# A GRU update written as z*h - (z-1)*n, its product z*h on GpSimd

## What was changed

Before, VectorE makes `h - n`, `(t+1) * (h-n)` and `0.5 * that + n` after n is there, where t is the tanh form of the gate z. After, ScalarE turns t into z with one more pass before its tanh for n, GpSimd multiplies z by h ahead of the low half of the same step, and VectorE makes `(z-1) * n` and subtracts it from z*h.

```diff
@@ ScalarE, step_of
                 for piece in late:
                     piece()
+                act.wait_ge(sem["z_ready"], steps + n + 2)
+                nc.scalar.activation(gz[k][:], gz[k][:], ACT.Identity, bias=halves[:, 0:1], scale=0.5).then_inc(sem["update_ready"], 1)
                 act.wait_ge(sem["pre_ready"], steps + n + 2)
                 nc.scalar.activation(gn[k][:], pre[k][:], ACT.Tanh, bias=bih[:, 2:3]).then_inc(sem["n_ready"], 1)
@@ GpSimd
+            def kept_part(steps, new, n):
+
+                s, k = n % QUADS, n % 2
+                pool.wait_ge(sem["update_ready"], steps + n + 1)
+                pool.wait_ge(sem["h_new"], new + n + 1)
+                nc.gpsimd.tensor_tensor(zd[k][:], gz[k][:], h[s][:], ALU.mult).then_inc(sem["zh_ready"], 1)
 ...
                 for k in range(STEPS):
+                    kept_part(r * STEPS, r * PRODUCED, k)
                     if k < STEPS - QUADS:
                         low_half(r * STEPS + (QUADS + k), k % QUADS)
                     for piece in beside[k]:
                         piece()
@@ VectorE, step_of
+                dve.wait_ge(sem["update_ready"], steps + n + 1)
                 dve.wait_ge(sem["n_ready"], steps + n + 1)
-                nc.vector.tensor_tensor(hd[k][:], h[s][:], gn[k][:], ALU.subtract).then_inc(sem["hd_ready"], 1)
+                nc.vector.scalar_tensor_tensor(hd[k][:], gz[k][:], 1.0, gn[k][:], ALU.subtract, ALU.mult).then_inc(sem["hd_ready"], 1)
                 dve.wait_ge(sem["hd_ready"], steps + n + 1)
-                dve.wait_ge(sem["z_ready"], steps + n + 2)
-                nc.vector.scalar_tensor_tensor(zd[k][:], gz[k][:], 1.0, hd[k][:], ALU.add, ALU.mult).then_inc(sem["zd_ready"], 1)
-                dve.wait_ge(sem["zd_ready"], steps + n + 1)
-                nc.vector.scalar_tensor_tensor(h[s][:], zd[k][:], 0.5, gn[k][:], ALU.mult, ALU.add).then_inc(sem["h_new"], 1)
+                dve.wait_ge(sem["zh_ready"], steps + n + 1)
+                nc.vector.tensor_tensor(h[s][:], zd[k][:], hd[k][:], ALU.subtract).then_inc(sem["h_new"], 1)
```

## What the kernel has to compute

```python
def _gru_cell(m, h, w_ih, w_hh, b_ih, b_hh):
    gi = m @ w_ih.T + b_ih
    gh = h @ w_hh.T + b_hh
    i_r, i_z, i_n = jnp.split(gi, 3, axis=-1)
    h_r, h_z, h_n = jnp.split(gh, 3, axis=-1)
    r = jax.nn.sigmoid(i_r + h_r)
    z = jax.nn.sigmoid(i_z + h_z)
    n = jnp.tanh(i_n + r * h_n)
    return (1.0 - z) * n + z * h
# layer 0:
A = (adj != 0).astype(x.dtype)
h = x
for l in range(5):
    m = jnp.einsum('bnd,de->bne', h, weight[l])
    agg = jnp.einsum('bij,bid->bjd', A, m)
    h = _gru_cell(agg, h, w_ih, w_hh, b_ih, b_hh)
# the stack:
h = jnp.maximum(_layernorm(x), 0.0); x = x + layer_0(h)   # gated network, above
h = jnp.maximum(_layernorm(x), 0.0); x = x + layer_1(h)   # gated mix of two linear maps, elu
h = jnp.maximum(_layernorm(x), 0.0); x = x + layer_2(h)   # five groups of nodes, two convolutions each
h = jnp.maximum(_layernorm(x), 0.0); x = x + layer_3(h)   # one graph convolution, relu
```

## The kernel as it stood

| what | value |
|---|---|
| time, median of 3 | 839.31 us |
| span of the profiled execution | 836.6 us |
| PE busy | 724.0 us (87%) |
| DVE busy | 674.1 us (81%) |
| ACT busy | 518.8 us (62%) |
| POOL busy | 327.3 us (39%) |
| chain that ended last | PE 43%; DVE 40%; ACT 8%; issue 6%; POOL 2% |
| busy tenths of PE in 40 slices | 3999898867999998886699999886899999887666 |
| busy tenths of POOL in 40 slices | 5114616332435624533414642733243442543520 |

### Its profile

How to read it: one execution, slowest core, us unless ns; L and a number is a source line. 1 busy time by engine, 2 the same in 40 slices (tenths; PEclk the granted TensorE clock), 3 DMA queues, 4 the chain that set the end, 5 groups by cost and what they waited for, 6 DMA issues and landing times.

```text
span 836.6 us, 13293 instructions
## 1 busy us (share of the span) xinstructions
PE 724.0 (87%) x4363; PEld 620.4 (74%) x4363; DVE 674.1 (81%) x1595; ACT 518.8 (62%) x1079; POOL 327.3 (39%) x429
## 2 busy tenths in 40 slices
PE   3999898867999998886699999886899999887666
PEld 2688686756888887685688888675788888777546
DVE  5799988894799998894669999889479889889362
ACT  4576666575578666465457867556567755656542
POOL 5114616332435624533414642733243442543520
PEclk9999999996999999995889999998799999999579
DMA  5512001000100002100200001200000000200001
GB/s 143 130 42 61 0 15 39 1 1 1 51 2 0 2 26 79 50 2 0 54 1 2 1 1 39 66 1 1 1 1 1 1 1 26 76 1 1 1 1 50
DMA packets 45824, 20.36 MB, mean 24 GB/s; under 512 B 8824, under 2 KB 45752, under 8 KB 45752
## 3 DMA queue, kind: packets, MB, share of 16 engines
q1 hardware_dynamic: 45752, 19.47, 8.7%
HBM read 15.27 MB, written 4.19 MB: 23 GB/s over the span
## 4 chain that ended last, share of the span: by engine, by line
PE 43%; DVE 40%; ACT 8%; issue 6%; POOL 2%; DMA 1%; DVEq 0%; SPq 0%
PE quad_bank L358 6%; PE quad_bank L356 6%; PE quad_bank L357 6%; DVE rh L1033 5%; PE bank L350 5%; DVE zd L1045 4%; DVE hd L1042 4%; DVE pre L1037 4%; ACT gn L680 3%; DVE stats L944 3%; ACT xn L629 3%; DVE h L1047 3%; DVE g_lo L1022 3%; PE bank L344 2%; PE quad_bank L587 2%
## 5 line engine op out<-in xcount | busy, mean ns | idle before, releaser
L856 POOL TENSOR_TENSOR h_lo<-h,h_hi 128x512 fp32r<-128x512 f32 x80 | 108.0, 1352 | 339.3 <-DVE h_hi L1018 339.3
L629 ACT ACTIVATE xn<-x_res,shift,rstd 128x128 f32<-128x128 f32 (+1 forms) x192 | 80.2, 484 | 41.3 <-POOL shift L846 40.8
L356 PE MATMUL quad_bank<-h_hi,whh_hi 128*128 128x512 f32 x240 | 103.9, 433 | 0.0
L356 PE MATMUL quad_bank<-g_hi,wc_hi 128*128 128x512 f32 x240 | 102.6, 427 | 1.3 <-DVE pre L1037 0.7
L680 ACT ACTIVATE gn<-pre,bih 128x512 f32<-128x512 f32 x80 | 57.8, 722 | 72.9 <-DVE pre L1037 72.4
L357 PE MATMUL quad_bank<-h_hi,whh_lo 128*128 128x512 f32 x240 | 96.9, 404 | 0.0
L358 PE MATMUL quad_bank<-h_lo,whh_hi 128*128 128x512 f32 x240 | 96.9, 404 | 0.0
L358 PE MATMUL quad_bank<-g_lo,wc_hi 128*128 128x512 f32 x240 | 95.5, 398 | 0.0
L357 PE MATMUL quad_bank<-g_hi,wc_lo 128*128 128x512 f32 x240 | 95.0, 396 | 0.0
L350 PEld LDWEIGHTS bank<-edge,hn 128*128 128x128 f32 x640 | 83.8, 195 | 12.5 <-DVE g_lo L1022 6.2
L350 PE MATMUL bank<-edge,hn 128*128 128x128 f32 x640 | 86.4, 279 | 5.2 <-DVE g_lo L1022 4.5
(11 more groups left out here) (153 smaller groups left out, 1752.9 us busy)
## 6 DMA issues: line engine op xcount, KB each, us to landing
x_in<-in_x SPq DMA_DIRECT2D x8, 512.0 KB, 5.0
adj_in<-in_adj SPq DMA_DIRECT2D x8, 512.0 KB, 4.8
x_res<-in_x SPq DMA_DIRECT2D x8, 512.0 KB, 5.7
out_x<-x_res SPq DMA_DIRECT2D x16, 256.0 KB, 2.3
w_sb<-in_L_gnn_W SPq DMA_DIRECT2D x1, 640.0 KB, 5.2
w_sb<-in_L_gnn_W SPq DMA_DIRECT2D x5, 128.0 KB, 4.9
rows<-in_adj SPq DMA_DIRECT2D x32, 0.6 KB
adjTI<-in_L_gnn_weight SPq DMA_DIRECT2D x1, 320.0 KB, 5.7
```

The source lines that it names most:

```text
L356: nc.tensor.matmul(dst[:], w_hi, m_hi, start=start, stop=False)
L629: last = nc.scalar.activation(dst[0:parts, j, :], src[0:parts, b, :], ACT.Relu, bias=shift[i][0:parts, b:b + 1], scale=rstd[i][0:parts, b: ...
L856: nc.gpsimd.tensor_tensor(h_lo[s][:], h[s][:], h_hi[s][:].bitcast(f32), ALU.subtract).then_inc(sem["h_lo_new"], 1)
```

## Expected

TensorE bounds most of the first fifteen steps, VectorE those from about 15. Four rounds losing about 4 us (16 us), less 8 us gained, net about 7 us slower: 846 us, range 834 to 860.

## On the chip

Slower: a run takes 0.77% more time than it did.

The changed kernel takes 845.87 us (median of 4, 844.77 to 846.87) against 839.68 us for the kernel before on the same chip: ratio 1.0077, interval 1.0061 to 1.0093. It is slower by 0.8%, some 6 us.

What follows compares the result with a forecast made beforehand.

Steps and rivals of the forecast that it cites:

- Late product in steps 16 and 17: GpSimd's product queues behind four adjacency operations; new state some 2 us later in step 16, 4 us in step 17.
- Steps 2 to 8: Also steps 18, 19: a normalisation's powers, 1.07 us and three small operations, precede the product and eat the 0.7 us saved.
- TensorE has no idle time in the first fifteen steps, a shorter VectorE row buys nothing: Most of a round's first fifteen steps: TensorE carries all 7.76 us between state turns, so shortening VectorE's row gains nothing.
- ScalarE's pass "mostly fits": ScalarE's new pass, about 0.7 us a step, mostly fits its idle time ahead of n, 0.9 us a step.
- the gain at 2 us a round and at the steps from 15 on: VectorE carries the chain from about step 15; 0.7 us gained in some three steps of each round, 8 us.

## Afterwards

### Why the prediction was right in its number and partly wrong in its steps

**The outcome and its cause.** Forecast were 846 us and a slower kernel; measured were 845.87 us against 839.68 us. The main cause is that the new state now waits for a 1.34 us product on GpSimd, which runs in order behind GpSimd's other work: with the product moved to VectorE's idle time, and all else of the change kept, the kernel takes 822.1 us, 2.0% less than before the change. The place of the product costs about 24 us; what the rest of the change gains, some 17 us, is eaten by it.

**Late product in steps 16 and 17: right for step 16, wrong for step 17.** I put the new states of these steps 2 and 4 us late, 4 us a round, because four adjacency operations stand ahead of each product. Step 16 came out as forecast: the four operations take 5.4 us, VectorE waits 3.5 us for the product, and the state is 2.0 us later than at the start of the step (done at 543.34 us against 537.99 us, in a step that began 3.3 us late). Step 17 added nothing. I had counted product, low half and adjacency work, 8 to 9.5 us on GpSimd between two products; but the low half is made in steps 0 to 15 only, and the products of steps 16 and 17 start 6.9 us apart (540.31 and 547.25 us), within the 7.5 us of a step before. So the loss here was 2 us a round and not 4. The wait of 3.5 us costs no more than that because the kernel before was already slow in this place: its three operations took 1.19, 1.64 and 1.41 us in step 16 instead of 0.69 us each, beside the same GpSimd work. With the adjacency work spread over four steps the kernel took 840.0 us, 5.9 us less.

**Steps 2 to 8: the loss was mis-sized.** I took the powers ahead of the product, small operations of a normalisation on GpSimd, to eat just the 0.7 us saved. They did more. Product 1.3 us, VectorE's rest 1.8 us, low half 1.3 us and powers 2.1 us close a ring of 6.5 us a step (products start at 449.71 and 456.21 us), where a step before took 6.1 us; in step 6, where two sets of powers stand in line, VectorE waits 2.75 us, and in steps 8 and 10, behind longer powers for the degrees, 1.4 and 1.3 us. By step 7 a round of the middle two has lost 3.2 us. With the product cut to 8 of its 512 columns at the same place the kernel takes 817.9 us; its third round loses nothing on balance up to step 11, though VectorE still waits 9.3 us for GpSimd in all.

**"TensorE has no idle time in the first fifteen steps, a shorter VectorE row buys nothing": true up to step 10, wrong after it.** I read TensorE's load off one stretch with steps of 7.76 us and carried it over to steps 11 to 15. Up to step 10 it holds: with the product on VectorE, or cut to 8 columns, the third round has gained nothing by step 11. In steps 11 to 15 a step lasted mostly 6.42 us and VectorE set it, idle for only 0.2 us; after the change they last mostly 5.76 us. The changed kernel wins 2.9 us there, and the two kernels just named, which had nothing to recover, win 2.2 and 2.4 us. Over steps 11 to 19 of that round they gain 3.9 and 4.3 us. I had put the gain at 2 us a round and at the steps from 15 on. So without a product in the way the row is worth twice what I gave it, and from step 16 on the product took it.

**ScalarE's pass "mostly fits": right in most steps, but I counted nothing for it.** Alone in the kernel before, it brings the time to 843.7 us, 5.0 us more. Its profile shows 1.5 us of this before the first pass, beside a granted clock of 0.72 against 1.00; the rest comes as 0.3 to 0.6 us in a few steps of each round. No run shows how much of it is left beside the other parts of the change.

**What was left out altogether.** VectorE's `(z-1)*n` reads two tiles of SBUF and so does GpSimd's product, and they do not run together: where they overlap, VectorE ends 0.54 to 0.64 us after the product, however early it began, and its mean length rises from 740 ns to 1134 ns. The Trainium skill, page "SBUF — State Buffer", section "SBUF: two separate sides", says that the port pair shared by VectorE and GpSimd "is an **exclusive lock**, not a bandwidth split"; for a VectorE operation with two SBUF inputs against a GpSimd operation that reads SBUF the later one then waits for the whole of the earlier. The rows agree. In part this only shows the lateness of the product at another place, since the new state needs both results. But it also keeps `(z-1)*n` from being done meanwhile: where that was over early, the new state started 0.1 us after the product (step 16), and in the ring 0.6 us after it. The difference, 0.5 us a step, is an estimate of the lock's own price; without it the ring would be 6.0 us, no longer than a step before. No run separates this from the length of the product.

So the number came out by luck, of errors that cancelled: 4 us a round of loss at steps 16 and 17 where 2 us were lost, no net loss in steps 2 to 8 where 3.2 us went in the middle rounds, no gain in steps 11 to 15 where some 3 us came back, and nothing for ScalarE's pass.

### What to carry to other kernels

Before moving an operation to an idle engine, draw its new queue: what stands ahead of it there, and whether its result feeds, through other engines, the next entry of the same queue. Here a product of 1.34 us on an engine that was busy 39% of the time cost more than one of 0.70 us on an engine that was busy 81% of the time, since the latter had a gap at the right place, the wait for n. Shortening the row after the late input is worth it (2% here), if what is taken out of the row goes into the wait ahead of that input on the same engine.

### What the runs showed of the hardware

- A VectorE operation with two SBUF inputs, 0.69 us long alone, made next to no headway while GpSimd's 128x512 product ran: in 57 of 80 steps it ended 0.54 to 0.64 us after the product, with lengths from 0.69 to 1.79 us. It holds the other way round too: in four steps of the changed kernel the product started 0.06 to 0.16 us after the VectorE operation, and took 1.67 to 1.78 us instead of 1.28 us.
- A VectorE operation held up in this way ended 0.28 us sooner than one that waited for the product's semaphore and then started (0.55 against 0.83 us after the product's end). Over the kernel the explicit wait cost 15 us, or 13 us without the late start of its profile.
- The start of the program differs between kernels whose code there is nearly the same: with a granted clock of 0.72 from 26 to 32 us, in five of the eight profiled kernels, the first step came 1.4 to 1.9 us later than in the three with 1.00. The three are the kernel before, the changed one and the one with the adjacency work spread. With the clock at its lower level (1.2 GHz) a 512-column matmul there took 0.63 us, at 2.4 GHz 0.39 us. One execution of each kernel was profiled, so this says nothing of the other executions; what sets the clock there was not tried.
